# Four-head attention scores as 64-row products, with the second key and query projections in other slots

## The diff under test

The scores of a head are now three terms, high by high, low by high and high by low; low by low is left out. Each term is two matmuls of 64 rows: the first 512 keys lie on partitions 0 to 63, the last 512 on partitions 64 to 127, and the query's high and low parts each stand on both halves. Keys therefore take half as many columns, and go to their places by other copies, with a small buffer k_swap between; the queries are copied six times instead of three for a pair. Low parts of the query no longer use x_stage and o_f as staging, so a few waits on those are gone. In the image body K1 and Q1 move from slots 19 and 18 to 11 and 13.

```diff
     PRO: (9 + LEAD, None,
-        {..., 9: "Vb", 14: "Q1", 16: "K1"},
+        {..., 9: "Vb", 14: "K1", 16: "Q1"},
     BODY: (0, None,
-        {0: "K0", 1: "Q0", 7: "Va", 9: "Vb", 15: "W0", 16: "W1", 18: "Q1", 19: "K1", 22: "g0", 23: "g1", 26: "va", 30: "vb"},
+        {0: "K0", 1: "Q0", 7: "Va", 9: "Vb", 11: "K1", 13: "Q1", 15: "W0", 16: "W1", 22: "g0", 23: "g1", 26: "va", 30: "vb"},
...
-        q_st = sb("q_st", [P, HEADS, HW], F32R)
-        k_hh = sb("k_hh", [P, HEADS, HW], F32R)
-        k_ll = sb("k_ll", [P, HEADS, HW], F32R)
+        q_hi = sb("q_hi", [P, HEADS, HW], F32R)
+        q_lo = sb("q_lo", [P, HEADS, HW], F32R)
+        k_hi = sb("k_hi", [P, HEADS, HALF], F32R)
+        k_lo = sb("k_lo", [P, HEADS, HALF], F32R)
+        k_swap = sb("k_swap", [P, HALF], F32R)
...
-        K_COPIES, Q_COPIES = 6, 3
+        K_COPIES, Q_COPIES = 6, 6
...
+            def swap_k(pair):
                 sp.wait_ge(lo_done, at.of("lo_done", f"K{pair}"))
...
+                for k, half in ((k_hi, low), (k_lo, high)):
+                    copy(k_swap[half, :].bitcast(F32), k[low, odd, :].bitcast(F32), k_dup[pair])
+                sp.wait_ge(k_dup[pair], done - 4 * 16)
+                for k in (k_hi, k_lo):
+                    copy(k[low, odd, :].bitcast(F32), k[high, even, :].bitcast(F32), k_dup[pair])
                 sp.wait_ge(k_dup[pair], done - 2 * 16)
+                for k, half in ((k_hi, low), (k_lo, high)):
+                    copy(k[high, even, :].bitcast(F32), k_swap[half, :].bitcast(F32), k_dup[pair])
+            def double_q(pair):
...
+                for q in (q_hi, q_lo):
+                    for half in (low, high):
+                        copy(q[half, odd, :].bitcast(F32), q[high, even, :].bitcast(F32), q_moved[pair])
+                sp.wait_ge(q_moved[pair], done - 2 * 16)
+                for q in (q_hi, q_lo):
+                    copy(q[high, even, :].bitcast(F32), q[low, even, :].bitcast(F32), q_moved[pair])
...
-                    for j in range(2):
-                        keys = slice(j * HALF, (j + 1) * HALF)
-                        last = products(dst[:, keys], [(q_st[:, h, q], k_hh[:, h, keys]),
-                                                       (q_st[:, h, q], k_ll[:, h, keys])])
+                    terms = ((q_hi, k_hi), (q_lo, k_hi), (q_hi, k_lo))
+                    for i, (lq, lk) in enumerate(terms):
+                        for j in range(2):
+                            rows, keys = slice(j * D, (j + 1) * D), slice(j * HALF, (j + 1) * HALF)
+                            last = nc.tensor.matmul(dst[:, keys], lq[rows, h, q], lk[rows, h, :], start=i == 0,
+                                                    stop=i == len(terms) - 1)
...
-                if h == 0 and c == 0:
-
-                    act.wait_ge(q_moved[0], projections(kind, n) * Q_COPIES * 16)
...
-                    if pair == 1:
-                        dve.wait_ge(v3_lo, at.of("v3_lo", "VS"))
-                    elif kind == BODY:
-                        dve.wait_ge(split_lo, at.base("split_lo"))
...
-                    if cc == 1:
-                        if kind == BODY:
-                            dve.wait_ge(q_moved[1], projections(kind, n) * Q_COPIES * 16)
-                    else:
+                    if cc == 0:
                         dve.wait_ge(affine_done, at.of("affine_done", "affine"))
```

More of the change, by code:

```diff
@@ L74 @@
     PRO: (9 + LEAD, None,
-        {0: "w0", 1: "w1", 2: "w2", 3: "K0", 4: "Q0", 5: "w3", 6: "w4", 7: "w5", 8: "Va", 9: "Vb", 14: "Q1", 16: "K1"},
+        {0: "w0", 1: "w1", 2: "w2", 3: "K0", 4: "Q0", 5: "w3", 6: "w4", 7: "w5", 8: "Va", 9: "Vb", 14: "K1", 16: "Q1"},
         {},
@@ L346, in stage_of, with key_pair @@
             return o_f[:, 1, :] if name in ("x1", "h0") else x_stage[:, :]
-        def lower_q(pair):
-            return x_stage[:, :] if pair == 1 else o_f[:, 0, :]
+        def key_pair(k, pair):
+            return k[:, 2 * pair:2 * pair + 2, :]
         def stage_tasks(sl, kind, n):
@@ L385, in copy @@
                 sp.dma_start(dst, src).then_inc(done, 16)
-            def duplicate_k(pair):
+            def swap_k(pair):
                 sp.wait_ge(lo_done, at.of("lo_done", f"K{pair}"))
                 even, odd, done = 2 * pair, 2 * pair + 1, projections(kind, n) * K_COPIES * 16
-                for k in (k_hh, k_ll):
-                    for half in (low, high):
-                        copy(k[half, odd, :].bitcast(F32), k[high, even, :].bitcast(F32), k_dup[pair])
+                if pair == 1:
+                    sp.wait_ge(k_dup[0], done)
+                elif kind == BODY:
+                    sp.wait_ge(k_dup[1], done - K_COPIES * 16)
+                for k, half in ((k_hi, low), (k_lo, high)):
[3 more added lines that the diff above has]
+                    copy(k[low, odd, :].bitcast(F32), k[high, even, :].bitcast(F32), k_dup[pair])
                 sp.wait_ge(k_dup[pair], done - 2 * 16)
[L395 to L400, removed]
+                for k, half in ((k_hi, low), (k_lo, high)):
+                    copy(k[high, even, :].bitcast(F32), k_swap[half, :].bitcast(F32), k_dup[pair])
+            def double_q(pair):
                 sp.wait_ge(lo_done, at.of("lo_done", f"Q{pair}"))
                 even, odd, done = 2 * pair, 2 * pair + 1, projections(kind, n) * Q_COPIES * 16
[L403 to L406, removed]
+                for q in (q_hi, q_lo):
[4 more added lines that the diff above has]
+                    copy(q[high, even, :].bitcast(F32), q[low, even, :].bitcast(F32), q_moved[pair])
             def load_residual(image):
@@ L435, in sp_part @@
             else:
-                duplicate_k(0)
-                stack_q(0)
+                swap_k(0)
+                double_q(0)
                 if kind == BODY:
                     load_residual(n)
-                stack_q(1)
-                duplicate_k(1)
+                swap_k(1)
+                double_q(1)
             if kind != LAST and not final_pass(kind, n):
@@ L445, in sp_part @@
                 if kind == PRO:
-                    sp.wait_ge(q_moved[1], Q_COPIES * 16)
+                    sp.wait_ge(v3_lo, at.of("v3_lo", "VS"))
                 else:
@@ L725, in fill_hi @@
                     t, pair = "QK".index(name[0]), int(name[1])
-                    dst = (q_st, k_hh)[t]
+                    dst = q_hi[:, 2 * pair, :] if t == 0 else key_pair(k_hi, pair)
+                    cols = src[:, :] if t == 0 else src[:, :].rearrange("p (j k) -> p j k", j=2)
                     if kind == PRO:
@@ L742, in fill_hi @@
                         act.wait_ge(copied[pair], (projections(kind, n) - 1) * copies * 16)
-                    last = upper(dst[:, 2 * pair, :], src[:, :], bias=bias0[:, t, pair:pair + 1])
+                    last = upper(dst, cols, bias=bias0[:, t, pair:pair + 1])
                 elif name[0] == "V":
@@ L768, in task @@
                     if name == "y0":
-                        act.wait_ge(ring_full, at.of("ring_full", "K1" if kind == PRO else
+                        act.wait_ge(ring_full, at.of("ring_full", "Q1" if kind == PRO else
                                                      (L1_UNITS[1], IT - 1, 0)))
@@ L803, in task @@
                     if kind == BODY and cc == 0:
-                        act.wait_ge(ring_full, at.of("ring_full", "K1"))
+                        act.wait_ge(ring_full, at.of("ring_full", "Q1"))
                     upper(chan_hi[:, cc, :], stage_of(name)).then_inc(split_hi, 1)
@@ L882, in fill_lo @@
                     pair = int(name[1])
-                    if pair == 1:
-                        dve.wait_ge(v3_lo, at.of("v3_lo", "VS"))
-                    elif kind == BODY:
-                        dve.wait_ge(split_lo, at.base("split_lo"))
-                    last = lower(lower_q(pair), src[:, :], q_st[:, 2 * pair, :], bias=bias0[:, 0, pair:pair + 1])
+                    last = lower(q_lo[:, 2 * pair, :], src[:, :], q_hi[:, 2 * pair, :], bias=bias0[:, 0, pair:pair + 1])
                 elif name[0] == "K":
@@ L891, in fill_lo @@
                         dve.wait_ge(vec_loaded, 10 * 16)
-                    last = lower(k_ll[:, 2 * pair, :], src[:, :], k_hh[:, 2 * pair, :], bias=bias0[:, 1, pair:pair + 1])
+                    last = lower(key_pair(k_lo, pair), src[:, :].rearrange("p (j k) -> p j k", j=2), key_pair(k_hi, pair),
+                                 bias=bias0[:, 1, pair:pair + 1])
                 elif name[0] == "V":
```

## The computation

```python
def layer0(x, Wp, bp, Wo, bo):            # x: 16 x 256 x 32 x 32; 4 heads, D_K = 64
    xt = x.reshape(B, C, H * W).transpose(0, 2, 1)
    qkv = (xt @ Wp.T + bp).reshape(B, -1, 4, 3 * 64)
    q, k, v = jnp.split(qkv, 3, axis=-1)
    attn = jax.nn.softmax(jnp.einsum('bihd,bjhd->bijh', q, k) * 64 ** -0.5, axis=2)
    res = jnp.einsum('bijh,bjhd->bihd', attn, v).reshape(B, -1, 256)
    return (res @ Wo.T + bo + xt).transpose(0, 2, 1).reshape(B, C, H, W)

def layer1(x, norm_w, norm_b, qkv_w, proj_w, proj_b):   # one head of 256 channels
    h = group_norm(x, norm_w, norm_b)                   # 8 groups
    q, k, v = jnp.split(jnp.einsum('oc,bchw->bohw', qkv_w, h), 3, axis=1)
    # softmax(q^T k * 256 ** -0.5) over the keys, times v, then proj_w and proj_b
    return x + proj
```

## Baseline

| what | before |
|---|---|
| median of three runs (lowest to highest) | 2989.81 us (2987.92 to 3001.31) |
| the profiled execution's own span | 2990.7 us |
| TensorE matmul busy | 2850.0 us, 95% |
| VectorE busy | 2009.8 us, 67% |
| ScalarE busy | 1963.6 us, 66% |
| GpSimd busy | 1166.1 us, 39% |
| chain that ended last | PE 80%, issue 7%, ACT 6%, DVE 4% |

### One profiled run, no edit

The page is one execution under the profiler, slowest core; times in us unless marked ns, Lnnn a source line. Parts: engine busy times, 40 slices in busy tenths (PEclk is TensorE's granted clock), DMA queues, the critical chain, the costliest instruction groups (busy, mean ns, idle before and its releaser), DMA issues.

```text
span 2990.7 us, 48898 instructions
## 1 busy us (share of the span) xinstructions
PE 2850.0 (95%) x15460; PEld 2375.1 (79%) x15460; DVE 2009.8 (67%) x3128; ACT 1963.6 (66%) x3306; POOL 1166.1 (39%) x665
## 2 busy tenths in 40 slices
PE   6999999999999999999999999999999999999988
PEld 5778878788887888878788787887878878788867
DVE  3876766757667586775767667676675766757653
ACT  3875766757667576765757667676675766757653
POOL 2543333434344343443434334333343433434332
PEclk8999999999999999999999999999999999999999
DMA  3220212102121120211202121021210212102000
GB/s 92 62 52 15 54 40 68 40 16 54 40 68 39 35 55 25 62 40 51 57 14 56 39 68 40 15 54 40 68 40 16 54 40 69 40 28 58 15 29 15
DMA packets 45930, 131.80 MB, mean 44 GB/s; under 512 B 8752, under 2 KB 10800, under 8 KB 45616
## 3 DMA queue, kind: packets, MB, share of 16 engines
q1 hardware_dynamic: 45616, 127.96, 16.5%
HBM read 35.66 MB, written 16.78 MB: 18 GB/s over the span
## 4 chain that ended last, share of the span: by engine, by line
PE 80%; issue 7%; ACT 6%; DVE 4%; DMA 1%; SPq 1%; ACTq 0%; POOL 0%; DVEq 0%
PE ring L470 38%; PE tbank L621 17%; PE acc L470 12%; PE acc L655 7%; PE acc L653 6%; ACT probs L700 2%; ACT probs L706 1%; DVE negmax L961 1%; ACT k_hh L692 1%; ACT pt_hi L692 1%; DVE x_stage L935 1%; DVE pt_lo L856 1%; DMA q_st<-o_f 1%; ACT og_hi L692 1%; DMA k_ll<-k_ll 1%
## 5 line engine op out<-in xcount | busy, mean ns | idle before, releaser
L1010 POOL TENSOR_TENSOR probs<-probs,rden 128x1024 f32<-128x1024 f32 x480 | 916.1, 1910 | 1474.3 <-DVE rden L967 1474.3
L692 ACT ACTIVATE pt_hi<-tbank 128x512 fp32r<-128x512 f32 x1280 | 699.1, 597 | 618.3 <-PE tbank L621 614.6
L856 DVE TENSOR_TENSOR pt_lo<-tbank,pt_hi 128x512 fp32r<-128x512 f32 x1280 | 819.1, 681 | 300.5 <-ACT pt_hi L692 293.7
L961 DVE TENSOR_REDUCE negmax<-ring 128x1 f32<-128x1024 f32 x640 | 777.9, 1216 | 146.1 <-PE ring L470 123.1
L700 ACT ACTIVATE probs<-ring,negmax 128x1024 f32<-128x1024 f32 x640 | 716.4, 1119 | 82.1 <-DVE negmax L961 78.1
L621 PE MATMUL tbank<-ident,probs 128*128 128x128 f32 x5120 | 682.3, 276 | 45.4 <-DVE pt_lo L856 39.9
L621 PEld LDWEIGHTS tbank<-ident,probs 128*128 128x128 f32 x5120 | 594.2, 142 | 161.3 <-DVE pt_lo L856 77.2
L470 PE MATMUL ring<-k_hh,q_st 128*128 128x512 f32 x1024 | 442.4, 432 | 43.1 <-ACT probs L700 35.2
L470 PE MATMUL ring<-k_ll,q_st 128*128 128x512 f32 x1024 | 404.8, 395 | 0.0
L655 PE MATMUL acc<-pt_lo,v_st 128*128 128x512 f32 x1024 | 402.4, 393 | 0.0
L653 PE MATMUL acc<-pt_hi,v_st 128*128 128x512 f32 x1024 | 400.3, 391 | 0.0
(11 more groups left out here) (105 smaller groups left out, 3633.3 us busy)
## 6 DMA issues: line engine op xcount, KB each, us to landing
k_hh<-k_hh SPq DMA_DIRECT2D x96, 256.0 KB, 2.9
k_ll<-k_ll SPq DMA_DIRECT2D x96, 256.0 KB, 4.3
resid<-in_x_dram SPq DMA_DIRECT2D x32, 512.0 KB, 4.4
out_dram<-resid SPq DMA_DIRECT2D x64, 256.0 KB, 2.2
x_stage<-in_x_dram SPq DMA_DIRECT2D x31, 512.0 KB, 3.3
q_st<-q_st SPq DMA_DIRECT2D x32, 256.0 KB, 3.6
q_st<-o_f SPq DMA_DIRECT2D x32, 256.0 KB, 3.9
q_st<-x_stage SPq DMA_DIRECT2D x32, 256.0 KB, 3.3
```

Of the source, the lines that this page charges most:

```text
L692: return nc.scalar.activation(dst, src, ACT.Identity, **kw)
L856: return nc.vector.tensor_tensor(dst, src, hi.bitcast(F32), ALU.subtract)
L961: nc.vector.tensor_reduce(negmax[:, b:b + 1], ring[ring_of(at, tile)][:, :], axis=AX.X, op=ALU.max, negate=True).then_inc(max_done, 1)
L1010: pool.tensor_tensor(probs[:, b, :], probs[:, b, :], rden[:, b:b + 1].to_broadcast([P, HW]), ALU.mult).then_inc(norm_pool, 1)
```

## Timing with the edit

Slower: a run takes 2.2% more time than it did.

The changed kernel takes 3058.04 us, median of four runs (3056.6 to 3061.65), against 2988.86 us for the kernel before, timed beside it. The ratio of the runs is 1.0215, 95% interval 1.0187 to 1.0243, so about 2% slower; the quotient of the two medians, 1.023, lies in that interval.

What follows compares the result with a forecast made beforehand. The prediction took TensorE to bound the kernel where the change acts. From 2990 us it subtracted 60 for the shorter head scores and 15 for the moved second projections, giving 2915 us, range 2850 to 3040.

Steps and rivals of the forecast that it cites:

- the halves run side by side: Head scores: paired 64-row products on both partition halves overlap, three steps a tile instead of four, 118 us over 512 tiles.
- six steps in a row: Head scores: the halves run one after the other, 236 us more, about 3225 us; chance 0.17.
- side case: Head tiles: switching between 128 and 64 rows costs 0.16 us twice a slot, 46 us slower in all; chance 0.12.
- main case: Whole kernel: half the head-score saving, 60 us, plus 15 us from the second projections, giving 2915 us; chance 0.62 faster.
- the saved step: Head scores: one 0.23 us step less a tile, 118 us over 512 tiles, of which an estimated half, 60 us, lands.
- the moved projections: Normalisation: second projections' evictions and copies leave it, where TensorE idles 3.49 of 30 us; 1 us an image, 15 us won.

## Review

### Why the prediction was wrong

The forecast was 2915 us, faster by 75; measured was 3058 us, slower by 69.

**The main cause.** Each head tile now goes from 128-row to 64-row products and back, between transposes, scores and values, and each change costs TensorE about 0.2 us (0.1 where it falls behind the transposes, whose next step is slow anyway). That is 0.3 to 0.4 us a tile, more than the 0.23 us that three steps save on four. With the same layout, copies and slots, the time by the number of changes a tile was 0.9912 of before with none (three 128-row products), 1.0215 with two (the change) and 1.0693 with four (one pair of the three replaced by a 128-row product). So the two changes of rows cost 3.0%, 91 us, and two more 4.8%, 143 us. Four 128-row steps instead of three pairs, on the same layout, were 36 us faster than the change. By these ratios the whole loss comes to 65 us: 29 for the new copies and slots, less 55 for the step saved, plus 91 for the changes of rows. Both 55 and 91 are less than 512 times 0.23 and 0.3 to 0.4 us, because TensorE waits more for the others where it has less to do: it idles 154.1 us with the two changes a tile and 192.8 without them.

**Right: the halves run side by side.** The prediction gave six steps in a row, 236 us, a chance of 0.17. In the trace a pair takes the step of one product, 0.23 us. The Trainium skill, "TensorE: Matmul & The Clock Gate", Part 3, says that products on different row groups run concurrently; this trace agrees, with that 0.23 us.

**The step that failed: the sum has no term for the change of rows.** The forecast was added up as 2990 - 60 - 15, which takes going from 128-row to 64-row products and back as free. The prediction had priced it, as a wait of 0.16 us for the end of a product, twice a tile, and put it into a side case (0.32 - 0.23 us a tile, 46 us slower) with a chance of 0.12; it gives no reason why the main case should be free of it. What the runs showed in place of nothing is 91 us, between three steps a tile with the two changes and three without. The price a tile from the rows of before was near (0.32 us forecast for the two changes, 0.3 to 0.4 read); the empty term and the chance were wrong. The change put two such changes into each of 512 tiles, so a price of 0.1 us each would already have taken most of 0.23. That the side case's 46 us slower lie near the 69 measured is partly luck: it lets the full price and the full saving land, 164 less 118 us, where 91 and 55 were measured, and it has nothing for copies and slots, which added 29. The range, too, ended at 3040 us, though a chance of 0.17 stood on 3225.

The Trainium skill, "TensorEngine Tiling (Array Packing)", Key Properties, says that changing the tiling mode drains the engine. The trace agrees that each change costs time, with steps of 0.42 to 0.44 us where each step changes the rows; that the time is a drain, or a wait for the end of the last product, is not shown. It also shows that the weights of the first product after a change start loading with the product and not ahead of it.

**The number nearly right, the reason in part: how much of the saved step lands.** The prediction kept half of the 118 us that one step less a tile would save, because VectorE and ScalarE were near their limit. With four 128-row products replaced by three on the same layout, the time fell by 1.84% of before, 55 us; TensorE's busy time fell by 76 us, and its idle time grew from 163.8 to 192.8 us. Its waits for VectorE's pt_lo grew from 30.7 to 40.2 us and for ScalarE's o_f from 27.1 to 33.5, but the one for the query's copies grew as well, from 21.6 to 27.2. In the change itself VectorE's limit did not come to bear: in the heads VectorE was busy 30.1 of 41.3 us, before 34.3 of 40.

**Wrong sign: the moved projections.** Moving K1 and Q1 to earlier slots was counted as 15 us won, because their evictions and copies leave the normalisation. With four 128-row products on the new layout, putting K1 and Q1 back into their old slots won 16 us. There they gave TensorE work while ScalarE squares the residual: its wait for those squares is 12.0 us before, 12.6 with the old slots and 27.1 with the new ones.

**Left out of the sum: the copies.** A query pair needs six copies instead of three, behind three rounds of key copies instead of two, all issued by one queue. TensorE's wait for them grew from 3.8 to 24.2 us. Without the low query part and its copies, and with four 128-row products, that wait (21.6 us in the kernel with them) was gone and the time fell by 39 us; that kernel also moves fewer bytes than the one before (106.6 against 131.8 MB), so the 39 us are not the longer chain alone. Issuing the query copies earlier in the same queue won nothing, since the key copies behind them were held back (from 2.90 to 9.50 us behind the first round) and a wait of 26.4 us for the query's copies remained.

**What stays open.** Copies and slots each count in the 29 us that the new layout costs with four 128-row products, but their single effects sum to 55 us, so they overlap with each other or with something that the layout gives back. How a change of rows divides into waiting for the last product and loading weights late was not separated.

### What to carry to other kernels

Two 64-row products on the two halves of the partitions run as one step, but count the places where TensorE changes between 64 and 128 rows: here each cost 0.1 to 0.2 us, the worth of about half to nearly one step of 512 columns (0.23 us), so one step saved per visit does not pay for going in and out. A filler that sits in a stage with a dependent chain on other engines is doing work there, so read what TensorE would wait for in its absence before moving it. A layout that needs more copies in rounds should be priced as a chain: its rounds times the time to landing, against the slots until the first use.

### What the runs showed of the hardware

A 64-row pair's record (0.50 us for x2 behind a change, 0.39 to 0.40 in a row) is no longer than that of one 128-row product, and the next pair starts 0.23 us later. A change between 64 and 128 rows delays the product after it by 0.09 to 0.10 us and the one after that by another 0.11, in either direction; with a change at every step both fall into one step of 0.42 to 0.44 us. The weights of the first product after a change start loading with that product (1265.38, 1317.87 and 1318.77 us), where those of the next load 0.23 us ahead of theirs (1265.49 for 1265.72). The granted clock was 1.00 in the stretches read, and its mean over the whole span 0.986 before and 0.991 after, so none of this is the clock.
